# Attention in groups of four heads with weighted values in four column groups, and a mixer in three overlapped stages

### Which function is being tuned?

```python
# mixer: z, f, o are two-tap convolutions of x
z = jnp.tanh(conv(W_z, b_z)); f = jax.nn.sigmoid(conv(W_f, b_f)); o = jax.nn.sigmoid(conv(W_o, b_o))
def step(c, zfo):
    zt, ft, ot = zfo
    c = ft * c + (1.0 - ft) * zt
    return (c, ot * c)
...
h = scan(step)                       # (8, 374, 128)
# attention, on x1 = layernorm(h); it begins with a layernorm of its own
h_ = layernorm(x1) * ln_w + ln_b
q, k, v = h_ @ Wq.T + bq, h_ @ Wk.T + bk, h_ @ Wv.T + bv      # in 8 heads of 16
content = einsum('bhqd,bhkd->bhqk', q + bias_u, k)
pos_score = _rel_shift(einsum('bhqd,hpd->bhqp', q + bias_v, pos_emb @ Wp.T))   # p: 511
attn = softmax((content + pos_score) * scale, axis=-1)
out = einsum('bhqk,bhkd->bhqd', attn, v)
h = h + x1 + out @ Wo.T + bo
# feed-forward, on layernorm(h)
out = swiglu(x, sw1, sw2, sw3)
for e in range(16):
    out = out + swiglu(x, w1[e], w2[e], w3[e]) * weights[..., e:e + 1]
h = h + out
```

### What does the change do?

Attention: the units of a batch are ordered by four heads ("quad"), query tile and head, so that four successive units are four heads of one query tile. The values lie in blocks of 32 columns, 16 of them a head's values and 16 zero. For a group of four units and each of three key chunks, four matmuls with 32 stationary columns each write to four different groups of 32 PSUM partitions; a quad's result is copied out at its end, so there are two copies, two broadcasts of the inverse sums, and an output projection of two halves. The spreading of k and q + u for head pairs 2 and 3 moves to the batch's own turn. A position-score buffer is waited for by head and query tile.

Mixer: x, its transpose, the gates and h have two buffers; x is transposed two batches ahead, the scan of batch b+1 is placed between the statistics and the normalising of batch b, and batch b-1 is transposed behind the normalising. The second layer norm's scale is worked out from the first one's variance, in the same power instruction. The setup of the attention weights is cut into eight parts, one a batch. Loops over batches are written out in the mixer, and one more turn of attention is.

```diff
+QUAD = 4
+GROUPS = UNITS // QUAD
+HP = P // QUAD
+def unit(s):
+    s = s % UNITS
+    quad, t, i = s // (QUAD * NT), s // QUAD % NT, s % QUAD
+    return quad, t, i, QUAD * quad + i
...
-def side_jobs(prev, nxt):
+def side_jobs(att, prev, nxt):
     jobs = []
+    if att:
+        jobs += [(2, "sk", 2), (5, "squ", 2), (8, "sk", 3), (11, "squ", 3)]
+    if prev:
+        jobs += [(2, "rt", 0), (4, "rb", 0), (6, "rb", 1), (7, "wo", 0), (10, "x2t", 0), (12, "gate", 0), (16, "count", 0)]
     if nxt:
-        jobs += [(0, "q", 0), (1, "k", 0), (3, "sqv", 0), (5, "sk", 0), (8, "v", 0), (9, "sqv", 1), (11, "squ", 0),
-                 (13, "sqv", 2), (14, "sk", 1), (15, "squ", 1), (17, "sk", 2), (18, "sqv", 3), (20, "squ", 2),
-                 (24, "sk", 3), (25, "squ", 3)]
-    if prev:
-        jobs += [(4, "rt", 0), (6, "rb", 0), (7, "wo", 0), (10, "x2t", 0), (12, "gate", 0), (16, "count", 0)]
+        jobs += [(0, "q", 0), (1, "k", 0), (3, "sqv", 0), (9, "sqv", 1), (13, "sqv", 2), (14, "v", 0), (15, "sk", 0),
+                 (17, "squ", 0), (18, "sqv", 3), (19, "sk", 1), (21, "squ", 1)]
...
-LOOP = B - 3
+LOOP = B - 4
...
             def pool_mixer(b):
-                inverse_root(2 * b)
-                inverse_root(2 * b + 1)
+                pw(var_ready, b + 1)
+                step.did(g.tensor_scalar_add(vareps[:, 0, :], mv[:, :, 1], EPS))
+                step.did(g.tensor_scalar(vareps[:, 1, :], mv[:, :, 1], 1.0 + EPS, EPS * EPS, ALU.mult, ALU.add))
+                step.settle()
+                g.tensor_tensor(rstd[:, :, :], vareps[:, :, :], minus_half[:, :, :], ALU.pow).then_inc(rstd_ready, 1)
+                pw(rstd_ready, b + 1)
+                pw(hx_ready, b)
+                g.tensor_scalar_add(rstd_1[:, :], rstd[:, 0, :], 1.0).then_inc(scales_ready, 1)
+                g.tensor_tensor(mean_rstd[:, :], mv[:, :, 0], rstd[:, 0, :], ALU.mult).then_inc(scales_ready, 1)
                 pw(hx_ready, b + 1)
...
             pe.wait_ge(setup_sb, 2)
-            pe_gates(0)
-            pe_attention_setup()
+            for b in range(2):
+                pe_x(b)
+                pe_gates(b)
+            for b in range(B):
+                pe_h(b)
+                if b + 2 < B:
+                    pe_x(b + 2)
+                if b > 0:
+                    pe_n2(b - 1)
+                if b + 2 < B:
+                    pe_gates(b + 2)
+                pe_attention_setup(b)
             pe.wait_ge(setup_sb, 10)
-            with pe.Fori(0, B - 1) as b:
-                pe_h(b)
-                pe_gates(b + 1)
-                pe_n2(b)
-            pe_h(B - 1)
...
+            def weighted_values(b, g, c):
+                if c >= NT or g >= GROUPS:
+                    return
+                quad, t = g // NT, g % NT
+                if c == 0:
+                    wait(pe, probsT_sb, UNITS * b + QUAD * (g + 1))
+                    if g == 0:
+                        pe.wait_ge(v_pad_ready, b + 1)
+                    if t == 0:
+                        wait(pe, oT_copied, 2 * b + quad)
+                rows = P if c < NT - 1 else T_LAST
+                for i in range(QUAD):
+                    ins = mm(bank[6][HP * i:HP * (i + 1), t * P:(t + 1) * P], v_pad[0:rows, c, QUAD * quad + i, :],
+                             probsT[0:rows, g % 2, i, c, :], start=c == 0, stop=c == NT - 1)
+                if c == NT - 1:
+                    ins.then_inc(av_done, 1)
...
-                    if (att and 5 <= s < UNITS) or (s < 5 and started):
-                        gh = NH * b + (s - 5) // NT
-                        hh, c = (s - 5) // NT % NH, (s - 5) % NT
...
-                        ins = mm(bank[6][:, 0:TP], v_diag[0:rows, c, hh, :], probsT[0:rows, hh % 2, c, :],
-                                 start=hh == 0 and c == 0, stop=hh == NH - 1 and c == NT - 1)
...
+                    if att and s >= 6:
+                        weighted_values(b, (s - 6) // QUAD, (s - 6) % QUAD)
+                    elif s < 5 and started:
+                        weighted_values(b - 1, (s - 6 + UNITS) // QUAD, (s - 6 + UNITS) % QUAD)
...
             def dve_norms(b):
-                dve.wait_ge(h_ps, b + 1)
-                h_rows = [bank[4][:, t * P:(t + 1) * P] for t in range(NT)]
-                x1_rows = [x1[:, t, :] for t in range(NT)]
-                norm_stats(h_rows)
-                normalise(x1, h_rows, 2 * b, None)
-                step.settle()
-                norm_stats(x1_rows)
+                wait(dve, n2_ps, b)
+                normalise(n2, h_rows(b), 1, b, n2_ready)
+                dve.wait_ge(scales_ready, 2 * b + 2)
                 wait(dve, hx_done, b)
-                v.tensor_tensor(hx_part[:, :], bank[4][:, 0:TP], x1[:, :, :].rearrange("p t d -> p (t d)"), ALU.add).then_inc(hx_ready, 1)
-                wait(dve, n2_ps, b)
-                normalise(n2, x1_rows, 2 * b + 1, n2_ready)
+                for t, src in enumerate(h_rows(b)):
+                    ins = v.tensor_scalar(hx_part[:, t * D:(t + 1) * D], src, rstd_1[:, t:t + 1], mean_rstd[:, t:t + 1],
+                                          ALU.mult, ALU.subtract)
+                ins.then_inc(hx_ready, 1)
...
-            with dve.Fori(0, B - 1) as b:
-                step.enter(b, PER)
+            for b in range(B):
+                dve.wait_ge(h_ps, b + 1)
+                norm_stats(h_rows(b))
+                if b + 1 < B:
+                    dve_scan(b + 1)
                 dve_norms(b)
-                dve_scan(b + 1)
-            step.leave(B - 1, PER)
-            dve_norms(B - 1)
```

More of the change, by code:

```diff
@@ L165 @@
 ATTENTION_END = range(5)
-FIRST, AFTER_FIRST = range(2), range(2, UNITS + 2)
+FIRST, AFTER_FIRST = range(2), range(2, UNITS + 1)
 SHARED_SPLITS = (4, 6, 8, 10, 12, 14)
@@ L369, in build @@
         g_lo = over("hi_qu", 0, "g_lo", [P, 3, PT], F32R)
-        y_rows = over("v_diag", F3, "y_rows", [P, 2, 4, D])
         yT = over("wT", 0, "yT", [P, 2, PT])
+        gates = [over("pos_in", i * 3 * TP, f"gates{i}", [P, 3, T]) for i in range(2)]
         H2_flat = H2[:, :, :].rearrange("p b d -> p (b d)")
@@ L457, in _ @@
             sp.dma_start(sum_dram[NTILES * P:NTILES * P + PT, :].rearrange("(t p) d -> p t d", p=P), pad_rows[:, :, 0:D]).then_inc(zeroed, 16)
-            with sp.Fori(1, B) as b:
+            for b in range(2, B):
                 load_x(b)
@@ L511, in _ @@
             sp_body(0, True, False, True)
-            with sp.Fori(1, 1 + LOOP) as b:
+            sp_body(1, True, True, True)
+            with sp.Fori(2, 2 + LOOP) as b:
                 sp_body(b, True, True, True)
@@ L636, in _ @@
             step.did(g.iota(ids_f[:], pattern=[[P, NT]], base=0, channel_multiplier=1, allow_small_or_imprecise_dtypes=True))
-            step.did(g.memset(minus_half[:], -0.5))
+            step.did(g.memset(minus_half[:, :, :], -0.5))
             step.did(g.memset(before[:], 0.0))
-            step.did(g.memset(hT[:, T:TP], 0.0))
+            for i in range(2):
+                step.did(g.memset(hT[i][:, T:TP], 0.0))
             step.did(g.memset(probs[:, :, T:TP], 0.0))
@@ L673, in _ @@
             pw(weights_in, 16 * WEIGHTS_IN)
-            split(t_ready, 1, t_k, hi_k, lo_k, 512)
+            for quad in range(2):
+                ins = g.tensor_copy(wo_pad[:, quad, :, 0:HD], att_raw[:, 3, quad * QUAD * HD:(quad + 1) * QUAD * HD].rearrange(
+                    "p (i d) -> p i d", d=HD))
+            ins.then_inc(wo_ready, 1)
             def copy_hn(b):
@@ L680, in copy_hn, with pad_v, scatter @@
                 g.tensor_copy(hnb[:, :], hnT[:, bass.ds(b * TP, TP)]).then_inc(hnb_ready, 1)
-            PER = 2
-            with pool.Fori(0, B - 1) as b:
-                step.enter(b, PER)
+            for b in range(B - 1):
+                if b == 4:
+                    split(t_ready, 1, t_k, hi_k, lo_k, 512)
                 pool_mixer(b)
-            step.leave(B - 1, PER)
-            def diag(b, h):
-                pw(av_done, NH * (b - 1) + h + 1)
-                g.tensor_copy(v_diag[:, :, h, h * HD:(h + 1) * HD], v_rows[:, :, h * HD:(h + 1) * HD]).then_inc(v_diag_ready, 1)
+            def pad_v(b):
+                wait(pool, av_done, GROUPS * b, pool_gate)
+                pw(misc_free, jobs_before(b))
+                g.tensor_copy(v_pad[:, :, :, 0:HD].rearrange("p t h d -> p (t h) d"),
+                              v_rows[:, :, :].rearrange("p t (h d) -> p (t h) d", d=HD)).then_inc(v_pad_ready, 1)
+            EARLY, LATE = range(8), range(8, NT * TOPK)
+            def scatter(which):
+                for c in which:
+                    pool.indirect_dma_start(xg_dram[:, :], bass.IndirectOffsetOnAxis(slot_i[:, c:c + 1], 0),
+                                            x2_row[:, c // TOPK, :], None).then_inc(scattered, 16)
             def split_low(w, s, piece):
@@ L701, in pool_body @@
             def pool_body(b, att, prev, nxt):
-                started = not (isinstance(b, int) and b <= 0)
```

(105 more changed lines are left out.)

266 lines of the change are left out of this document (128 added, 138 removed).

### What does the profiler show before the change?

One profiled execution on the slowest core, in us unless ns is written; L12 is line 12 of the kernel. 1 busy time (PEld: TensorE's weight loads), 2 busy tenths in 40 slices (PEclk: granted clock), 3 DMA queues, 4 the chain that ended last, 5 costly groups with the idle time before them and its releaser, 6 DMA issues.

```text
span 1493.9 us, 25808 instructions
## 1 busy us (share of the span) xinstructions
PE 1386.6 (93%) x6752; PEld 1031.4 (69%) x6752; DVE 1036.1 (69%) x2303; ACT 994.1 (67%) x2004; POOL 658.2 (44%) x637
## 2 busy tenths in 40 slices
PE   6668999999999999999999999999989999999993
PEld 3334555555555558788888888888868888888873
DVE  2660556766675778777777877878767777777782
ACT  3225767766766655557777777777757777777762
POOL 4231014234314353001446466666666666666662
PEclk8775799999999999999999999999999999999997
DMA  2005667766768721432434345444444444444412
GB/s 53 21 5 198 218 202 248 245 200 229 267 208 285 239 75 50 138 98 64 121 94 124 97 118 151 136 135 135 135 116 135 135 135 135 136 135 141 137 24 52
DMA packets 179625, 207.87 MB, mean 139 GB/s; under 512 B 13041, under 2 KB 143088, under 8 KB 179440
## 3 DMA queue, kind: packets, MB, share of 16 engines
q1 hardware_dynamic: 158640, 191.98, 40.2%
q0 software_dynamic: 20928, 15.22, 6.2%
HBM read 135.55 MB, written 73.13 MB: 140 GB/s over the span
## 4 chain that ended last, share of the span: by engine, by line
PE 77%; DVE 10%; issue 4%; ACT 3%; POOL 2%; DMA 1%; POOLq 0%; DVEq 0%; SPq 0%; ACTq 0%
PE bank L1000 12%; PE bank L1002 11%; PE bank L1001 11%; PE bank L953 7%; PE bank L941 6%; PE bank L1019 5%; PE bank L1020 5%; PE bank L1021 5%; PE bank L925 4%; PE bank L934 2%; DVE same L1553 2%; PE bank L882 2%; POOL rstd L657 1%; PE bank L883 1%; DVE bank L1586 1%
## 5 line engine op out<-in xcount | busy, mean ns | idle before, releaser
L1212 ACT CAST g_hi<-bank 128x512 fp32r<-128x512 f32 (+2 forms) x415 | 240.2, 579 | 231.7 <-DVE bank L1586 227.2
L1542 DVE TENSOR_TENSOR g_lo<-bank,g_hi 128x512 fp32r<-128x512 f32 (+2 forms) x415 | 281.5, 678 | 148.1 <-ACT g_hi L1212 143.7
L1586 DVE TENSOR_TENSOR bank<-act_a,bank 128x512 f32<-128x512 f32 (+2 forms) x415 | 282.4, 680 | 20.2 <-PE bank L1002 8.2
L1237 ACT ACTIVATE act_a<-bank 128x512 f32<-128x512 f32 (+2 forms) x415 | 245.5, 592 | 14.9 <-PE bank L1002 9.5
L758 POOL DMA_INDIRECT token_sums<-y_rows,row_id x124 | 193.1, 1557 | 73.6 <-issue 37.5
L1002 PE MATMUL bank<-x_hi,lo_hnT 128*128 128x512 f32 (+1 forms) x550 | 217.5, 395 | 0.0
L1019 PE MATMUL bank<-g_hi,hi 128*128 128x512 f32 (+3 forms) x495 | 177.0, 358 | 9.1 <-DVE g_lo L1542 9.1
L1020 PE MATMUL bank<-g_lo,hi 128*128 128x512 f32 (+3 forms) x495 | 175.0, 353 | 0.0
L1021 PE MATMUL bank<-g_hi,lo 128*128 128x512 f32 (+3 forms) x495 | 174.3, 352 | 0.0
L1430 DVE CUSTOM_DVE_ANT_0 score<-bank,pos_in 128x374 f32<-128x374 f32 x192 | 104.4, 544 | 100.0 <-PE bank L925 61.6
L698 POOL TENSOR_TENSOR lo<-raw,hi 128x768 fp32r<-128x768 f32 (+2 forms) x120 | 153.6, 1371 | 28.3 <-ACT hi L1154 28.3
(11 more groups left out here) (247 smaller groups left out, 2952.5 us busy)
## 6 DMA issues: line engine op xcount, KB each, us to landing
raw<-in_ffn_w SPq DMA_DIRECT2D x78, 682.5 KB
pos_scores<-pos_out SPq DMA_DIRECT2D x64, 768.0 KB, 3.8
pos_in<-pos_scores SPq DMA_DIRECT2D x192, 187.0 KB, 3.2
raw<-in_ffn_w SPq DMA_DIRECT2D x39, 640.0 KB
xe<-dispatched_x SPq DMA_DIRECT2D x23, 288.0 KB, 2.8
dispatched_x<-pad_rows SPq DMA_DIRECT2D x16, 144.0 KB, 1.9
xe<-dispatched_x SPq DMA_DIRECT2D x16, 144.0 KB, 2.2
token_sums<-y_rows,row_id POOLq DMA_INDIRECT x124, 5.1
```

The source lines that it names most:

```text
L1212: nc.scalar.copy(g_hi[0:rows, buf, 0:w], bank[3 + buf][0:rows, 0:w]).then_inc(g_hi_ready, 1)
L1237: f(act_a[0:rows, buf, 0:w], bank[buf][0:rows, 0:w], ACT.Silu).then_inc(silu_ready, 1)
L1542: v.tensor_tensor(g_lo[0:rows, buf, 0:w], bank[3 + buf][0:rows, 0:w], g_hi[0:rows, buf, 0:w].bitcast(F32), ALU.subtract).then_inc(g_lo_rea ...
L1586: v.tensor_tensor(bank[3 + buf][0:rows, 0:w], act_a[0:rows, buf, 0:w], bank[3 + buf][0:rows, 0:w], ALU.mult).then_inc(product_ready, 1)
```

### How fast was the old version?

| what | before |
|---|---|
| median of three runs | 1499.38 us (1495.34 to 1499.81) |
| profiled execution's own time | 1495.69 us |
| its span in the trace | 1493.9 us |
| TensorE busy | 1386.6 us (93%) |
| VectorE busy | 1036.1 us (69%) |
| ScalarE busy | 994.1 us (67%) |
| GpSimd busy | 658.2 us (44%) |
| chain that ended last, TensorE's share | 77% |

### What was predicted before the run?

The prediction took a chain across GpSimd and VectorE to bound the mixer and TensorE to bound attention. Its terms, mixer, filling turn and attention, summed as 1499 - 30 - 5 - 66 = 1398 us, range 1358 to 1442.

### Faster or slower?

Run time went down by 3.9%.

The kernel took 1438.46 us (median of four runs, 1434.26 to 1449.95) against 1499.58 us (four runs as well): 61 us less, a ratio of 0.9611 with a 95% interval of 0.9553 to 0.9669.

A forecast was written before the change was run, and what follows sets the result against it.

The forecast's parts named there:

- Attention: Attention, bounded by TensorE: a batch falls from 53.3 to 45 us, 8.3 x 8 = 66 us less.
- the mixer: Mixer: from 10.6 to an estimated 7.5 us a batch, about 30 us less.
- The mechanism: Mixer: loses one power and its second statistics, and scans the next batch while GpSimd works.
- The limit: Mixer after the change: VectorE and TensorE together set 7.5 us a batch.
- The filling turn: First filling turn, TensorE at 0.50 of its clock: four spread jobs fewer, 5 us less.
- the weighted values: Attention: 24 pieces of 0.65 us, 15.6 us a batch, cost 3.9 us with four column groups abreast.
- The reserve of 5 us: Attention: 45 us a batch expected, not 40, with three engines so close and chained from unit to unit.
- The way to the slower side: Attention: groups not abreast, 96 more passes a batch at perhaps 0.1 us, about 1541 us; slower 0.05.

### Why was the prediction right in the sum and wrong in its parts?

The measured 1438.46 us lies at the upper end of the range given, 1358 to 1442 us, and 40 us above the likeliest time, 1398 us. The change is faster mainly because of the mixer: put into the kernel before by itself it brought 1500.58 us down to 1461.93 us, 38.6 of some 61 us. Attention gave about 20 us by difference, not 66.

- The mixer was forecast at 7.5 us a batch and 30 us less (8 x 3.1 makes 25 of them; the other 5 have no term). It takes 6.36 us (10.64 before), its first batch is transposed at 23.36 us instead of 27.07 with the attention setup no longer ahead of it, and its last batch ends 37 us earlier. The mechanism held: the second round over GpSimd is gone and the scan stands in GpSimd's time. The limit was named wrongly: not VectorE and TensorE set the pace but a chain of GpSimd and VectorE, in which GpSimd has 3.94 us (0.41 and 0.80 on the variance, the power 1.73, the addition 1.00) and VectorE's scaling 1.8. Which of the mixer's parts gives how much was not tried apart.
- The filling turn, in which the position scores of batch 0 are made before its first score, was to give 5 us, having fewer jobs at half the clock. It gave 1.5: the first scores come at 110.07 us instead of 148.87, 38.8 us earlier, of which 37.3 are the mixer's. The first score waits for a position-score read in both traces, and extra matmuls that kept the clock up until about 109 us moved it by 1.8 us only.
- Attention was forecast to fall from 53.3 to 45 us a batch. Both ends were off. The start came from counting 72 exponentials in a window of 160 us; a marker that comes once a batch shows 51.9 us. The other end, measured at the full clock, is 47.1 us: 4.8 us less a batch, not 8.3.
- The term that was mis-sized is the weighted values. A piece is what one slot multiplies of them. Before, a batch had 24 pieces of 0.65 us, 15.6 us; forecast were 3.9 us, a quarter of it, and so 40 us of TensorE. The groups do run abreast (four passes start within 0.06 us), and with a group's matmuls reordered so that the three key chunks of one head follow each other, which lets them overlap less, a batch took 51.5 us. The Trainium skill, TensorEngine Tiling (Array Packing), Key Properties, states that tiles work in parallel; the trace agrees. But a piece still costs 0.45 us on the path in a slot that spreads k or q behind it (1.11 us with it, 0.66 without); 18 of them at that price are some 8 us a batch: it starts 0.09 us late, the next matmul starts 0.36 us behind it, and the weights behind it load only then. A slot with a piece became 0.10 to 0.20 us shorter in the two kinds of slot compared, and 18 pieces stand where 24 stood: 6 x 0.65 + 18 x 0.10 to 0.20 make 5.7 to 7.5 us a batch, less the second broadcast and the doubled output projection, against 4.8 measured. The Trainium skill, TensorEngine Tiling (Array Packing), Key Properties, also says that changing the tiling mode drains TensorE; the 0.09 us agrees. With the three chunks of a group in one row, 12 turns fewer a batch, the median was 7 us lower, not clear of the noise.
- The reserve of 5 us, from 40 to 45 us a batch, for waits between engines so close to each other was not where the time went: TensorE was itself still the limit, busy 58.06 of 60 us. One new wait was not foreseen. SyncE, whose queue runs in order, stands at the store of the normalised rows, the position writes behind it go out late, ScalarE waits for them, and TensorE stands 1.4 us. With that store placed later a batch took 46.2 us and the median was 1432.98 us, with an interval that overlaps that of the kernel after.
- What the clock takes of attention's gain was not in the forecast. 4.8 us a batch would be 38 us over eight batches, and attention gave about 20. In the profiled run the clock fell to half in one batch behind such a pause, and the batch took 56.6 us instead of 47.1; it fell again in the last batch, which took 46.9 us where it took 41.7 before. With the new mixer alone the mean granted clock of the runs was 0.965 to 0.967, with the new attention 0.940 to 0.953. What makes it fall is in part open: five other pauses behind the same wait went by without a fall within the profiled run. With the store later the traced run showed no fall between 150 and 440 us, but the mean clock of its runs was 0.947 to 0.958. With matmuls added to fill TensorE's pauses, and the store left where it was, the kernel took 1455.02 us at 0.941 to 0.958; with both, 1429.85 us at 0.972 to 0.974.
- The way to the slower side, groups that do not run abreast and 96 more passes a batch for 1541 us, did not come. Even with the three key chunks of one head put behind each other, which leaves less overlap, the kernel took 1457.48 us, below the kernel before, since the mixer's share stays and attention is no worse than it was.

So the sum held by luck more than by its terms: the range was wide, the time lies 4 us inside it, and the mixer gave 8 us more while attention gave some 45 less.

### What carries over to other kernels?

Price a change of array form by the distance from the matmul ahead to the one behind it, not by the columns streamed: with four groups abreast a piece of 0.65 us was to cost a quarter, 0.16 us, and it cost 0.45 us in the kind of slot compared. Take a stage's period from a marker that occurs once a period, not from a count in a window. When a stage gets faster, look again at queues that issue in order: a store that waits for late rows holds back everything behind it (here about 1 us a batch). Look at the granted clock of every run as well: two kernels that differ by 35 us in their batches at the full clock were 19 us apart.

### What was not expected of the hardware?

- GpSimd's power took 1.37 us for 6 columns a partition with VectorE idle beside it and 0.88 us for 3, so one power for two saved some 0.4 us besides a round between the engines. But GpSimd is slower beside VectorE's scan: the power and the two instructions ahead of it took 2.94 us there and 1.80 us in the last turn, which has no scan. That VectorE's work is the cause is read from these turns, not from a run that changes it alone.
- Four matmuls on four column groups start within 0.06 us, and in the order meant to put them in turn those on different groups still overlapped: 0.57 us a piece with two heads in it two by two, 0.78 us with three on one head, 0.36 us with one on each of four.
- Half the clock was cheap in one stretch and dear in another: ahead of the first score, which waits for position scores, the full clock with extra matmuls gained 1.8 us; inside batch 0, where TensorE is full, half the clock cost some 11 us (49.4 against 37.9 us from the first score to the batch's end), and in a later batch 9.5 us.
